# Input projection of a recurrence block as seven block products over 512 rows, with its split weights reloaded from DRAM

### What does this kernel compute?

```
lam    = sigmoid(log_lambda_raw)
values = (1 - lam) * (x @ Wb.T + bb)          # the projection that the change touches
h[t]   = lam * h[t-1] + values[t]             # recurrence over the 8192 rows
z      = layernorm(h @ Wc.T + bc + x) * gamma + beta
x1     = layernorm(x + z)
q      = int8 rounding of x1 by row, rhs rounded to int8 by column
y      = layernorm(x1 + (q @ q_rhs) * scales)
```

### Which lines change?

The projection is taken over four tiles (512 rows, `QT`) at once and cut into blocks: x into 2 x 2 blocks of 256 rows by 512 inputs, Wb into 2 x 2 blocks of 512 by 512. Seven block products replace eight, each of 4 output tiles times 12 matmuls of 256 columns, so 336 matmuls of 256 columns for 512 rows where there were 384. The operand sums of x (`x_sum1` to `x_sum4`) and the low halves of the seven x operands (`low_x`) are made by VectorE, the high halves by ScalarE (`high_x`). Results go to `h`, which now holds two pairs: ScalarE writes the first contribution of each of the 16 tiles (`settle`), VectorE adds another one to each of the 16 (`grow`). Two of three PSUM banks (`GA`) keep adding products in place, one (`GR`) takes products 1, 3 and 5, one half at a time.

The seven split weight operands are made once at the start, in two SBUF slots (`wo`), stored in DRAM (`wsd`, 1 MiB each) and loaded again from there for each four tiles, 7 MiB per 512 rows. x in its untransposed form is loaded twice, once into `Z` (for x + bc, now done in place) and once into `R`, which goes from three buffers to two. The orders of calls of all five engines are new; their loop bodies now cover four tiles. The block products of the second matrix and the third product do the same work as before.

```
+QT = 512
...
+    wsd = nc.dram_tensor("wsplit", [7, 128, 4096], BF16)
...
-        wbh = sbt("wbh", K8 * D, BF16)
-        wbl = sbt("wbl", K8 * D, BF16)
+        wo = [sbt(f"wo{i}", 4096, BF16) for i in range(2)]
...
-        xh = sbt("xh", K8 * CT, BF16)
-        xl = sbt("xl", K8 * CT, BF16)
-        xst = sbt("xst", K8 * CT)
-        h = sbt("h", K8 * CT)
+        xo = [sbt(f"xo{i}", 2048, BF16) for i in range(2)]
+        xb = {n: sbt("xb" + n, D) for n in "abcde"}
+        h = sbt("h", 2 * K8 * CT)
...
-        R = [sbt(f"R{i}", D) for i in range(3)]
+        R = [sbt(f"R{i}", D) for i in range(2)]
...
-        G = [E(nc.psum_tensor(f"G{i}", [128, 512], F32)) for i in range(3)]
...
+        hv = [h[:, i * 2048:(i + 1) * 2048].rearrange("p (j t) -> p j t", j=K8) for i in (0, 1)]
...
+        XHOME = {"A11": "a", "A12": "b", "S2": "a", "S1": "c", "S3": "e", "S4": "b", "A22": "d"}
...
+            def load_z(n):
+                if n >= 4:
+                    e.wait_ge(S["v_r2"], n - 3)
...
+                e.dma_start(Z[n % 4][:], bass.AP(xd, n * 128 * D, [[D, 128], [1, D]])
+                            ).then_inc(S[f"d_z{n % 4}"], 16)
             def load_x(n):
-                if n >= 3:
-                    e.wait_ge(S["v_r1"], n - 2)
+                if n >= 2:
+                    e.wait_ge(S["v_r1"], n - 1)
...
-                e.dma_start(R[n % 3][:], bass.AP(xd, n * 128 * D, [[D, 128], [1, D]])
-                            ).then_inc(S[f"d_r{n % 3}"], 16)
-            def load_xt(c):
+                    e.wait_ge(S["a_bh"], BH["T4"] + n + 1)
+                    e.wait_ge(S["bl_T4"], n + 1)
+                e.dma_start(R[n % 2][:], bass.AP(xd, n * 128 * D, [[D, 128], [1, D]])
+                            ).then_inc(S[f"d_r{n % 2}"], 16)
+            def load_xt(c, n):
+                if c:
+                    m = {"a": 2, "b": 5, "c": 3, "d": 6}[n]
+                    e.wait_ge(S["a_xh"], 7 * (c - 1) + m + 1)
+                    e.wait_ge(S["v_xl"], 7 * (c - 1) + m + 1)
+                    if n != "b":
+                        e.wait_ge(S["v_xs" + {"a": "4", "c": "2", "d": "1"}[n]], c)
+                o = ("bd".count(n)) * 512 * T + c * QT + ("cd".count(n)) * CT
+                e.dma_start(xb[n][:].rearrange("p (k t) -> p k t", k=4),
+                            bass.AP(xTd, o, [[T, 128], [128 * T, 4], [1, CT]])
+                            ).then_inc(S["d_x" + n], 16)
...
+            def store_w(m):
+                n = PRODUCTS[m][1]
+                e.wait_ge(S["a_bh"], BH[n] + (4 if m == 0 else 2))
+                e.wait_ge(S["bl_" + n], 4 if m == 0 else 2)
+                e.dma_start(bass.AP(wsd, m * 128 * 4096, [[4096, 128], [1, 4096]]), wo[m % 2][:]
+                            ).then_inc(S[f"d_ws{m % 2}"], 16)
+            def load_w(c, m):
+                g = 7 * c + m
+                e.wait_ge(S["p_x"], 2 * (g - 1))
                 if c == 1:
-                    e.wait_ge(S["a_x0"], 8)
-                    e.wait_ge(S["v_x0"], 8)
-                else:
-                    e.wait_ge(S["a_xh"], 2 * (c - 1))
-                    e.wait_ge(S["v_xl"], 2 * (c - 1))
-                e.dma_start(xst[:].rearrange("p (k t) -> p k t", k=K8),
-                            bass.AP(xTd, c * CT, [[T, 128], [128 * T, K8], [1, CT]])
-                            ).then_inc(S["d_xt"], 16)
-            def load_wb(k, half):
-                if half == 0:
-                    e.dma_start(xst[:, k * CT:(k + 1) * CT],
-                                bass.AP(xTd, k * 128 * T, [[T, 128], [1, CT]])
-                                ).then_inc(S[f"d_wb{k}0"], 16)
-                e.dma_start(wbs[half][k],
-                            bass.AP(wbTd, k * 128 * D + half * 512, [[D, 128], [1, 512]])
-                            ).then_inc(S[f"d_wb{k}{half}"], 16)
+                    e.wait_ge(S[f"d_ws{m % 2}"], 16 * (m // 2 + 1))
+                    if m < 2:
+                        e.wait_ge(S[f"d_ws{g % 2}"], 16 * (4 - g % 2))
+                e.dma_start(wo[g % 2][:], bass.AP(wsd, m * 128 * 4096, [[4096, 128], [1, 4096]])
+                            ).then_inc(S[f"d_wl{g % 2}"], 16)
...
+            for k in range(0, NQ - 3):
+                load_w(k + 2, 1)
+                load_z(4 * k + 5)
+                store_y(4 * k)
+                load_x(4 * k + 4)
+                load_w(k + 2, 2)
+                store_y(4 * k + 1)
+                load_w(k + 2, 3)
+                load_x(4 * k + 5)
+                turn_q(4 * k + 2)
+                turn_q(4 * k + 3)
+                load_w(k + 2, 4)
+                load_xt(k + 3, "a")
+                load_z(4 * k + 6)
+                load_xt(k + 3, "c")
+                load_w(k + 2, 5)
+                load_xt(k + 3, "b")
+                store_y(4 * k + 2)
+                load_z(4 * k + 7)
+                load_x(4 * k + 6)
+                store_y(4 * k + 3)
+                turn_q(4 * k + 4)
+                load_w(k + 2, 6)
+                load_xt(k + 3, "d")
+                load_x(4 * k + 7)
+                load_w(k + 3, 0)
+                turn_q(4 * k + 5)
+                load_z(4 * k + 8)
...
             def x_bc(n):
-                e.wait_ge(S[f"d_r{n % 3}"], 16 * (n // 3 + 1))
+                e.wait_ge(S[f"d_z{n % 4}"], 16 * (n // 4 + 1))
                 if n == 0:
                     e.wait_ge(S["d_bc"], 16)
-                if n >= 4:
-                    e.wait_ge(S["v_r2"], n - 3)
...
-                e.tensor_tensor(Z[n % 4][:], R[n % 3][:], bcr[:], OP.add).then_inc(S["g_xc"], 1)
+                e.tensor_tensor(Z[n % 4][:], Z[n % 4][:], bcr[:], OP.add).then_inc(S["g_xc"], 1)
             def x_beta(n):
-                e.wait_ge(S["g_xc"], n + 1)
+                e.wait_ge(S[f"d_r{n % 2}"], 16 * (n // 2 + 1))
                 if n == 0:
                     e.wait_ge(S["d_beta"], 16)
-                e.tensor_tensor(R[n % 3][:], R[n % 3][:], bet[:], OP.add).then_inc(S["g_xb"], 1)
+                e.tensor_tensor(R[n % 2][:], R[n % 2][:], bet[:], OP.add).then_inc(S["g_xb"], 1)
...
-            def group(c, j):
-                n = 8 * c + j
-                bk = G[n % 3]
-                e.wait_ge(S["a_v"], n % 3 + 1 if c == 1 and j < 3 else n - 2)
-                i = 0
-                for w, x in ((wbh, xh), (wbl, xh), (wbh, xl)):
-                    for k in range(K8):
-                        ins = e.matmul(bk[:, 0:CT], w[:, k * D + j * 128:k * D + (j + 1) * 128],
-                                       x[:, k * CT:(k + 1) * CT], start=(i == 0), stop=(i == 23))
-                        i += 1
-                ins.then_inc(S["p_g"], 1)
...
+            def wx(s, j):
+                w, x = wo[s], xo[s]
+                for a, b in ((0, 0), (2048, 0), (0, 1024)):
+                    for r in range(4):
+                        yield (w[:, a + r * 512 + j * 128:a + r * 512 + (j + 1) * 128],
+                               x[:, b + r * CT:b + (r + 1) * CT])
...
+            def group(c, m, half):
+                g = 7 * c + m
                 if half == 0:
...
+                    else:
+                        e.wait_ge(S[f"d_wl{g % 2}"], 16 * ((g - 7) // 2 + 1))
+                    e.wait_ge(S["a_xh"], g + 1)
+                    e.wait_ge(S["v_xl"], g + 1)
+                if m % 2 == 0:
+                    bk = GA[half]
+                    if m == 0:
+                        if c:
+                            e.wait_ge(S["a_ev6"], 4 * (c - 1) + 2 * half + 2)
+                    elif m == 2:
+                        e.wait_ge(S["a_ev0"], 4 * c + 2 * half + 2)
+                    elif m == 4:
+                        e.wait_ge(S["a_ev2"], 4 * c + 2 * half + 2)
+                    else:
+                        e.wait_ge(S["v_ev4"], 4 * c + 2 * half + 2)
+                else:
+                    bk = GR
+                    if half:
+                        e.wait_ge(S[f"v_ev{m}"], 4 * c + 2)
+                        if m == 3:
+                            e.wait_ge(S["a_ev3"], 4 * c + 2)
+                    elif m == 1:
+                        if c:
+                            e.wait_ge(S["v_ev5"], 4 * c)
+                    elif m == 3:
+                        e.wait_ge(S["v_ev1"], 4 * c + 4)
+                    else:
+                        e.wait_ge(S["v_ev3"], 4 * c + 4)
+                        e.wait_ge(S["a_ev3"], 4 * c + 4)
+                for o in range(2):
+                    for i, (w, x) in enumerate(wx(g % 2, 2 * half + o)):
+                        ins = e.matmul(bk[:, o * CT:(o + 1) * CT], w, x,
+                                       start=(i == 0 and o == 0 and m in (0, 1, 3, 5)),
+                                       stop=(i == 11), skip_group_check=True)
+                ins.then_inc(S["p_x"], 1)
...
+            for k in range(0, NQ - 3):
+                group(k + 2, 0, 0)
+                product(2 * k + 2, 2)
+                group(k + 2, 0, 1)
+                product(2 * k + 2, 3)
```

(115 more changed lines are left out.)

### Where does the old version spend its time?

One profiled execution on the slowest core, in us unless ns is written; L12 is line 12 of the kernel. 1 busy time (PEld: TensorE's weight loads), 2 busy tenths in 40 slices (PEclk: granted clock), 3 DMA queues, 4 the chain that ended last, 5 costly groups with the idle time before them and its releaser, 6 DMA issues.

```text
span 1572.4 us, 32126 instructions; the slowest of 8 cores (1556.7 to 1572.8 us)
## 1 busy us (share of the span) xinstructions
PE 1477.6 (94%) x9699; PEld 966.8 (61%) x9856; DVE 1115.3 (71%) x1839; ACT 857.9 (55%) x1423; POOL 752.4 (48%) x488
## 2 busy tenths in 40 slices
PE   3795999999999999999999999999999999999983
PEld 2563666666666666666666666666666666666631
DVE  4985767776777776677677667767766776766875
ACT  3544555455665555565555556565555655555555
POOL 2445454455545454554545455454545444454650
PEclk9998999999999999999999999999999999999997
DMA  6675323223232313322231333223132322323212
GB/s 188 187 159 72 94 67 95 55 81 95 88 87 69 95 49 87 95 88 82 74 94 45 92 90 93 79 77 87 49 95 89 94 70 86 80 56 95 68 54 67
DMA packets 137353, 136.30 MB, mean 87 GB/s; under 512 B 82400, under 2 KB 115168, under 8 KB 137184
## 3 DMA queue, kind: packets, MB, share of 16 engines
q1 hardware_dynamic: 135104, 134.24, 30.9%
q10 hardware_dynamic: 2080, 0.01, 0.1%
HBM read 81.80 MB, written 33.56 MB: 73 GB/s over the span
## 4 chain that ended last, share of the span: by engine, by line
PE 88%; DMA 3%; DVE 3%; issue 3%; ACT 2%; SPq 1%; DVEq 0%; POOL 0%; ACTq 0%; POOLq 0%
PE G L517 35%; PE PX L557 20%; PE M L576 13%; PE PY L557 10%; PE PZ L557 5%; PE G L495 3%; PE G L503 2%; DMA qw<-qT 1%; DMA Z<-wbT 1%; DMA R<-wbT 1%; DVE U L809 0%; ACT junk L1233 0%; DMA qT<-q 0%; DVE Z L759 0%; DVE wbl L843 0%
## 5 line engine op out<-in xcount | busy, mean ns | idle before, releaser
L576 PE MATMUL M<-qw,qT 128*128 128x512 bf16 x937 | 230.2, 383 | 37.7 <-DMA qT<-q 33.1
L1172 ACT ACTIVATE h<-G,omlbb,oml 128x256 f32<-128x256 f32 x251 | 136.7, 559 | 202.4 <-PE G L517 196.3
L342 POOL TENSOR_TENSOR Z<-R,bcr 128x1024 f32<-128x1024 f32 x64 | 153.1, 2392 | 191.7 <-DMA R<-x 188.2
L517 PE MATMUL G<-xl,wbh 128*128 128x256 bf16 x1736 | 225.0, 273 | 0.0
L517 PE MATMUL G<-xh,wbl 128*128 128x256 bf16 x1736 | 225.0, 273 | 0.0
L517 PE MATMUL G<-xh,wbh 128*128 128x256 bf16 x1736 | 225.0, 273 | 0.0
L355 POOL TENSOR_TENSOR hlA<-h,hhA 128x512 bf16<-128x512 f32 x96 | 118.4, 1234 | 204.4 <-ACT hhA L1182 204.4
L517 PEld LDWEIGHTS G<-xh,wbh 128*128 128x128 bf16 x1736 | 169.9, 98 | 64.9
L700 DVE TENSOR_TENSOR_SCAN h<-lam,carry,h 128x256 f32<-128x256 f32 x248 | 199.5, 819 | 1.7 <-issue 1.1
L800 DVE SCALAR_TENSOR_TENSOR U<-M,stat,csr 128x512 f32<-128x512 f32 x128 | 92.9, 743 | 137.0 <-PE M L576 137.0
L576 PEld LDWEIGHTS M<-qw,qT 128*128 128x128 bf16 x1024 | 100.8, 99 | 143.9 <-issue 38.0
(11 more groups left out here) (154 smaller groups left out, 2512.8 us busy)
## 6 DMA issues: line engine op xcount, KB each, us to landing
R<-x SPq DMA_DIRECT2D x64, 512.0 KB, 4.2
y<-U SPq DMA_DIRECT2D x64, 512.0 KB, 3.2
xst<-xT SPq DMA_DIRECT2D x31, 1024.0 KB, 6.6
U<-rhsT SPq DMA_DIRECT2D x6, 512.0 KB, 6.3
Z<-wbT SPq DMA_DIRECT2D x8, 256.0 KB, 10.3
qw<-wcT SPq DMA_DIRECT2D x4, 512.0 KB, 11.0
R<-wbT SPq DMA_DIRECT2D x6, 256.0 KB, 6.2
xst<-xT SPq DMA_DIRECT2D x8, 128.0 KB, 7.4
```

The source lines that it names most:

```text
L342: e.tensor_tensor(Z[n % 4][:], R[n % 3][:], bcr[:], OP.add).then_inc(S["g_xc"], 1)
L517: ins = e.matmul(bk[:, 0:CT], w[:, k * D + j * 128:k * D + (j + 1) * 128], x[:, k * CT:(k + 1) * CT], start=(i == 0), stop=(i == 23))
L576: ins = e.matmul(M[half][:, 0:512], qT[n % 2][:, k * 128:(k + 1) * 128], qw[:, k * D + half * 512:k * D + (half + 1) * 512], start=(k == 0 ...
L1172: e.activation(h[:, j * CT:(j + 1) * CT], bk[:, 0:CT], AF.Identity, bias=omlbb[:, j:j + 1], scale=oml[:, j:j + 1]).then_inc(S["a_v"], 1)
```

### How fast was the old version?

| | before |
|---|---|
| time, median of 3 runs | 1574.9 us (1573.18 to 1634.67) |
| profiled execution's own time | 1574.95 us |
| its span on the slowest core | 1572.8 us (cores 1556.7 to 1572.8) |
| TensorE busy | 1477.6 us, 94% of the span |
| VectorE busy | 1115.3 us, 71% |
| ScalarE busy | 857.9 us, 55% |
| GpSimd busy | 752.4 us, 48% |
| HBM read, written | 81.80 MB, 33.56 MB on this core |
| mean granted TensorE clock | 0.983 to 0.988 of full speed |

### Faster or slower?

The kernel now needs 11.1% more time.

The changed kernel takes 1749.5 us (median of 4 runs, 1746.52 to 1754.51) where the kernel before takes 1575.6: ratio 1.111, 95% interval 1.108 to 1.115. It is slower by 174 us. The prediction was 1535 us, so it missed both the side and the size. Each time in the experiments is that of one fast execution: one more of run 2 (1725.62 us) and two of run 5 (1642.59 and 1737.36 us), in which the cores of one die took longer at a lower granted clock, are left out.

What follows compares the result with a forecast made beforehand. TensorE was taken to bound the kernel, with VectorE nearly a second bound. From 1575 us, 83 saved, plus 20 lost in the rounds, 18 at the start and 5 at the end gave 1535 us, range 1503 to 1580.

Steps and rivals of the forecast that it cites:

- TensorE bounds the kernel: In the rounds TensorE is busy without a gap; four tiles fall from 92.0 to 86.8 us, 83 us over sixteen rounds.
- The DMA step: In the rounds, traffic rises from 81 to about 200 GB/s; a weight operand has about 12 us to land.
- Late loads are possible but not the rule: Weight operand loads in the rounds might sometimes land late, as traffic exceeds the 181 GB/s of the start.
- VectorE's load: In each four tiles VectorE's work rises from 65.2 to 79 us, 82 of 86.8 with short waits.
- Losses in the rounds: Most rounds run near TensorE's bound, with 0 to 3 us lost in each, about 20 us in all.
- The way to the other side: VectorE's fixed order makes TensorE wait each round, 94 us for 92, about 1620 us; slower by over 2%: 0.09.
- The start: Before the rounds, VectorE's weight sums and splits (some 15 us) and a four-tile-deep pipeline add about 18 us.
- the end: At the kernel's end, where clock and load are low, about 5 us are lost.

Runs made afterwards that it cites:

- run 2: Changed kernel with VectorE's four sums of x and seven low halves of x on 64 of 1024 columns from the second four tiles: 1711.3 us.
- run 5: Changed kernel with weight reloads of 256 of 4096 columns and GpSimd's additions of bc and beta on 64 of 1024 columns from tile 4: 1570.7 us.

### Why was the prediction wrong?

The prediction said 1535 us and the kernel took 1749.5. The main cause of the measured outcome is that seven 1 MiB weight reloads per four tiles stand in SyncE's DMA queue ahead of the small transposes of q (the int8 values), which TensorE's third product waits for. With these reloads cut to 64 KB the kernel took 1652.2 us, and with all their bytes kept but issued from ScalarE's queue 1669.2 us. The second cause is that VectorE's instructions are stretched while GpSimd adds over full tiles: with short reloads, cutting those additions too took the time from 1652.2 to 1570.7 us. The third is a start that is 61 us longer. Below, a round is four tiles, and the middle is the 13.5 rounds between the transposes of tiles 4 and 58: 1245.9 us before, 1365.8 after.

- **TensorE bounds the kernel, and seven products for eight save 5.2 us in each four tiles.** The size was right as work: four tiles need 86.8 us of TensorE at full clock, and with the weight bytes, VectorE's new work on x (operand sums and low halves) and the GpSimd additions all cut the rounds took 88.5 us. As a saving of time it failed, because TensorE did not stay fed. In the middle it was idle for 142 us and lost 52 us more to a granted clock of 0.96. The clock was 1.00 in the rounds before, without gaps.
- **The DMA step failed, and it carries the largest part.** The prediction put the cost of the DMA traffic at nothing. It asked whether a 1 MiB operand lands within the 12 us of a product, and it does: it took 6.0 us, and TensorE never waited for one in the rounds. It did not ask what stands behind the operand in the queue. The transposes of q landed in 3.0 us before and in 6.6 us (median, up to 11.8) after, and TensorE waited 98 us for them in 1100. "Late loads are possible but not the rule" was true of the loads and left out the transfer that mattered. Bandwidth was the wrong question too: the reloads moved to another queue gave back 85 of the 89 us that the middle gained when the bytes were taken away, with the 16 DMA engines no less busy (0.57 of the time against 0.53). The move also spared SyncE a wait, but by it a transpose was issued only 0.3 us sooner after q was ready. The Trainium skill's page "DMA: Bandwidth & Descriptors", section "Queues, rings and completion order", says that descriptors of one queue are consumed in ring order and that a DMA engine takes turns between queues packet by packet; the traces agree: the transposes landed in 6.6 us behind the reloads in one queue and in 4.5 us with the reloads in another. The same page's section "Issuing engines are not separate DMA queues" says that issuing from several engines saves only the sequencer's time; here the move was worth 80 us, most of it by an earlier landing after the issue, and the measurement decides.
- **VectorE's load was mis-sized: 79 us a round forecast, 86.6 measured (before 65.7).** The instructions added were counted rightly. With short reloads and the GpSimd additions cut VectorE took 76 us a round (946.2 of 1100 us, at 88.8 us a round). What was missing is that durations read in one order of calls do not hold in another: the scans took 0.78 us each before and 1.05 to 1.13 after, because some now fall beside GpSimd's additions of 2.3 to 2.5 us (those with no GpSimd instruction beside them took 0.74 in both kernels). The new work has the same fault: the sums and low halves of x, priced at 1.22 us, took 1.20 to 2.26 by group. Before, the stretching fell most on the rounding of q, at 1.73 us on average, which takes 0.71 after.
- **Losses in the rounds were put at about 20 us in all.** Measured against the 1172 us that TensorE needs at full clock the middle lost 194. The cuts give 89 us to the weight bytes in the queue, 79 to GpSimd's full-tile additions, 4 to VectorE's own work on x once the others are gone, and 22 are left at 88.5 us a round. The shares depend on the sequence of the cuts, as they overlap: VectorE's work on x cut first was worth 23 us, cut after the weights 37, and cut last 4.
- **The way to the other side named the smaller cause, and half of its mechanism.** The prediction's slow case was a VectorE in fixed order at 94% load that makes TensorE wait, at 1620 us. With VectorE's work on x cut and the traffic kept the kernel still took 1711.3 us, and TensorE waited as long as ever for the transposes (97.1 us in 1100, 97.9 without the cut). VectorE did become a bound once the weight bytes were gone (93% busy), but more by stretched instructions than by added ones: from there, cutting GpSimd's additions gave 79 us in the middle and cutting VectorE's work on x 37.
- **The start was put at 18 us and cost 61; the end was put at 5 us more and was 9 us shorter.** The start stood at 284 to 305 us in all six experiments, since their cuts begin with the second four tiles. In it VectorE is busy 231 us where it was busy 167, and the granted clock is 0.90 (0.96 before). That points to the seven split weight operands, which the prediction put at some 15 us of VectorE there, but no run tested it. A part is work done earlier: TensorE has 100 more matmuls behind it at that point, and the end is shorter.

### What carries over to other kernels?

Before adding transfers, list what is behind them in the same queue: here a small transfer on the critical path paid for the large ones issued just ahead of it, and the large prefetches in a queue of their own gave back 80 us. When work goes to VectorE, find out which of its instructions will run beside GpSimd's full-tile operations, and do not price them by their mean in another order of calls. A saving in matmuls counts only while TensorE stays fed: here it was 5.2 of 92 us a round, and gaps of up to 5.9 us took more than that, the second time by a lower granted clock.

### What did the hardware show?

- **A VectorE instruction can stand still for as long as a GpSimd one lasts.** A scan of 0.74 us took 2.91 us beside an addition of 2.34 us that began with it. Scans with no GpSimd instruction beside them took 0.74 us in both kernels; beside a full-tile addition they took 1.89 us on average in the changed one, and beside narrower GpSimd operations 1.18, so those stretch them as well. In the rounds of the changed kernel several VectorE operations with two inputs in SBUF were longer than before (the product with gamma 1.67 us for 1.27, the last residual addition 1.85 for 1.59), while the eviction from PSUM (0.68 and 0.69) and the reduction (1.21 and 1.21) were not. The Trainium skill's page "SBUF — State Buffer", section "Who interferes with whom", says that a VectorE instruction with two SBUF inputs contends with a GpSimd instruction that reads SBUF, that one with at most one such input outside the two-port modes does not, and that the shared ports are an exclusive lock. The trace agrees: the scan's 2.91 us are about its own 0.74 after 2.34 of GpSimd, less some overlap, and the eviction with its one SBUF input kept its time. One input is no safeguard by itself: in the kernel before, the rounding of q has one, and took 2.76 us beside a full-tile addition (24 of 48) and 0.69 with nothing beside it. No trace shows whether it ran in a two-port mode.
- **The price of that is large and can hide.** GpSimd did the same additions in both kernels, 64 of each kind, 153.1 and 162.9 us before, 159.0 and 161.6 after. What changed is which VectorE instructions met them: before, half of the roundings of q, in rounds in which TensorE waited for nothing; after, the scans, the product with gamma and the last residual addition. Cutting these additions to 64 columns was worth 81 us once the weight bytes were gone.
- **A gap costs twice.** Eight matmuls of the third product took 1.73 us at full clock (granted clock 1.00) and 3.24 us right after a wait of 5.1 us (0.58). Over the middle 142 us of gaps came with 52 us of slower matmuls.
